# A twelve-stage decoder: layer-norm statistics made in the tail of the stage before, and weights loaded one stage ahead

**Profile.** How to read it: one execution, slowest core, us unless ns; L and a number is a source line. 1 busy time by engine, 2 the same in 40 slices (tenths; PEclk the granted TensorE clock), 3 DMA queues, 4 the chain that set the end, 5 groups by cost and what they waited for, 6 DMA issues and landing times. The chain is left out here.

```text
span 3345.0 us, 48804 instructions
## 1 busy us (share of the span) xinstructions
PE 2945.5 (88%) x18490; PEld 1975.2 (59%) x18490; DVE 1907.8 (57%) x3043; ACT 1454.3 (43%) x2382; POOL 1199.0 (36%) x995
## 2 busy tenths in 40 slices
PE   7879999999999998999998696899686878899877
PEld 6645555545555546878885465899565565344445
DVE  6655665656556655224227774556446758666575
ACT  3334444444444444333324264576432625355554
POOL 0136666666665670000004341566142403121232
PEclk9979999999999998999998797899798989799989
DMA  1100000000000002111100103777201000000000
GB/s 57 54 1 1 1 1 1 1 1 1 1 1 1 1 1 59 51 45 45 51 19 17 36 1 127 212 201 197 69 1 34 2 7 10 2 1 1 1 30 29
DMA packets 117082, 114.51 MB, mean 34 GB/s; under 512 B 22779, under 2 KB 102677, under 8 KB 116853
## 3 DMA queue, kind: packets, MB, share of 16 engines
q1 hardware_dynamic: 103125, 97.66, 9.4%
q0 software_dynamic: 7488, 9.48, 1.6%
q10 hardware_dynamic: 6240, 4.26, 0.4%
HBM read 100.81 MB, written 11.47 MB: 34 GB/s over the span
## 5 line engine op out<-in xcount | busy, mean ns | idle before, releaser
L787 POOL TENSOR_TENSOR acc<-acc,pf 128x512 f32<-128x512 f32 (+1 forms) x448 | 564.2, 1281 | 254.4 <-ACT pf L914 254.3
L971 DVE TENSOR_REDUCE mxa<-ps 128x1 f32<-128x512 f32 x512 | 327.2, 681 | 229.3 <-PE ps L833 227.4
L914 ACT ACTIVATE pf<-ps 128x512 f32<-128x512 f32 x512 | 278.0, 595 | 318.7 <-PE ps L808 293.4
L821 PE MATMUL ps<-pf,v 128*64 128x512 f32 (+1 forms) x1152 | 311.6, 619 | 0.0
L3648 ACT ACTIVATE pT<-ps 128x1024 f32<-128x1024 f32 (+1 forms) x192 | 154.2, 811 | 130.6 <-PE ps L3566 129.9
L3660 DVE TENSOR_REDUCE mx<-ps 128x2 f32<-128x1024 f32 (+1 forms) x192 | 175.1, 952 | 43.1 <-PE ps L3553 36.7
L1168 POOL TENSOR_TENSOR x<-x,ys 128x256 f32<-128x256 f32 x16 | 11.9, 742 | 508.8 <-DVE ys L1373 508.8
L833 PE MATMUL ps<-kH,qH 64*128 64x512 f32 x512 | 158.3, 442 | 23.7 <-DVE mc L979 18.5
L1786 POOL TENSOR_TENSOR e<-e,sm 128x1232 f32<-128x1232 f32 x48 | 108.0, 2249 | 172.5 <-DVE sm L2050 172.5
L2309 PE MATMUL ps<-xT,w1r 128*128 128x128 f32 x1248 | 148.3, 278 | 0.0
L2505 DVE TENSOR_TENSOR w_lo<-w2a,w_hi 128x2048 fp32r<-128x2048 f32 x39 | 89.4, 2293 | 101.6 <-ACT w_hi L2398 101.6
(11 more groups left out here) (558 smaller groups left out, 7379.6 us busy)
## 6 DMA issues: line engine op xcount, KB each, us to landing
w1r<-in_f_w SPq DMA_DIRECT2D x39, 1024.0 KB, 5.3
w_raw<-in_c_h SPq DMA_DIRECT2D x32, 512.0 KB, 3.6
w2a<-in_f_w SPq DMA_DIRECT2D x8, 1024.0 KB, 13.4
w_raw<-in_c_w SPq DMA_DIRECT2D x32, 128.0 KB, 2.3
x<-in_x SPq DMA_DIRECT2D x1, 2048.0 KB, 8.3
moe_rows<-rowbuf ACTq DMA_DIRECT2D x4, 512.0 KB, 7.8
moe_acc<-x ACTq DMA_DIRECT2D x1, 2048.0 KB, 9.5
x<-moe_acc SPq DMA_DIRECT2D x1, 2048.0 KB, 8.2
```

The costliest lines, as they stand in the source:

```text
L787: pool.tensor_tensor(now[0:r, :], now[0:r, :], pf[0:r, n % RING, a, :], ALU.add).then_inc(added.sem, 1)
L821: ins = pe.matmul(g.bk(3)[SIDE[a], :], v[0:r, u // 2 % 2, t, u % 2 * P + a * HD:u % 2 * P + (a + 1) * HD], pf[0:r, n % RING, a, :], start= ...
L914: act.activation(pf[0:r, n % RING, a, :], g.bk(bk.bank[f"s{n}_{a}"])[0:r, :], ACT.Exp, bias=bias)\
L971: dve.tensor_reduce(mxa[:, q % 2, half, a, j:j + 1], g.bk(4 + a), AXX, ALU.max).then_inc(bk.release(f"m{q}_{i}_{a}"), 1)
```

**Starting point.**

| what | value |
|---|---|
| median of 3 runs | 3352.23 us (3350.82 to 3352.44) |
| the profiled execution | 3346.68 us, span 3345.0 us, mean granted TensorE clock 0.941 |
| TensorE matmul busy | 2945.5 us (88%) |
| VectorE busy | 1907.8 us (57%) |
| ScalarE busy | 1454.3 us (43%) |
| GpSimd busy | 1199.0 us (36%) |
| starts of stages in the trace | L1 context attention 1895.1, L1 ffn 2044.0, L2 attention 2384, mask context attention 2578.5, L2 ffn 2705.7, L3 attention 2761.0 (head block 2771.4, scores 2851.6), plain context attention 3179.5, L3 ffn 3310.0 |

**Reference program.**

```python
x = x + _L0_attn_ref(_layernorm(x), ...)                       # gated recurrence
x = x + _L0_xattn_ref(ctx_1024, _layernorm(x), ...)
x = x + _L0_ffn_ref(_layernorm(x), ...)
x = x + _L1_attn_ref(_layernorm(x), ...)                       # linear attention with two decays
x = x + _L1_xattn_ref(ctx_1024, ctx_1024, _layernorm(x), ...)  # 77 context rows, exp feature map
x = x + _L1_ffn_ref(_layernorm(x), ...)                        # 8 experts, the best 2 of each row
x = x + _L2_attn_ref(_layernorm(x), ...)                       # linear attention, a norm of its own behind it
x = x + _L2_xattn_ref(ctx_1024, ctx_1024, _layernorm(x), mask, ...)
x = x + _L2_ffn_ref(_layernorm(x), ...)                        # dense, and 8 gated low-rank parts
x = x + _L3_attn_ref(_layernorm(x), ...)                       # causal, low-rank keys and queries, 16 heads
x = x + _L3_xattn_ref(_layernorm(x), ctx_1024, ctx_1024, ...)
x = x + _L3_ffn_ref(_layernorm(x), L3_ffn_weight)              # x @ sign(weight).T
```

**Modification.** Five parts. Stages before L1 attention are unchanged.

- **Statistics in a tail.** Four helpers, `rows_vector` (bn_stats and the six small operations of tiles a to b), `variance_vector` (the six alone), `inverse_vector` and `root_scalar`, take the place of the ones for all 16 tiles. In the tails of the three context attentions, behind chunk 2's additions, the statistics of tiles 0 to 11 (EARLY = 12) are made, the root at the end of ScalarE's list, the inverse ahead of chunk 3's additions; in L1 attention those of tiles 0 to 7, between the last four additions; in L3 attention and L2 ffn those of tiles 0 to 11.
- **The next stage** makes z of its first chunk at once, and the statistics of the remaining tiles beside it. In the mask context attention, behind L2 attention, all 16 stay where they were.
- **Loads ahead.** `load_ahead` puts the next stage's first loads at the end of SyncE's list: for the exp and mask context attentions, the router (gm, bt, rws), the L2 ffn (gus, w, v), and the L3 ffn (w). In the plain one, the 16 small loads go to the L3 attention's score block, and wk, wq, cT come first.
- **L3's weights.** L2 ffn loads the eight tiles at its start and multiplies them out (`next_weights`) in iteration 0, in banks 5, 6 and 7, into `w3`. L3 attention's first block is gone.
- **Memsets.** Of `qp` and `kp` only the part [..., 3, :] is zeroed (128 x 512 each), at the start of the head block; `v_all` is zeroed at the start of the score block, where TensorE waits for it (`ones_put`) after its first scores.

The diff, cut to its core:

```diff
+def variance_vector(g, dve, a, b, spread, link):
+    bt, bn = g.bt[:, :, a:b], g.bn[:, a:b, :]
...
+    dve.scalar_tensor_tensor(bt[:, 1, :], bt[:, 0, :], D / 4.0, bt[:, 1, :], ALU.mult, ALU.add).then_inc(spread.sem, 1)
+def rows_vector(g, dve, a, b, spread, link):
+    link(moments(g, dve, range(a, b)))
+    variance_vector(g, dve, a, b, spread, link)
+def inverse_vector(g, dve, a, b, rooted, nth, link):
+    dve.wait_ge(*rooted.at(0, nth))
+    link(dve.reciprocal(g.rstd[:, a:b], g.std[:, a:b]))
+def root_scalar(g, act, a, b, spread, rooted, nth):
+    act.wait_ge(*spread.at(0, nth))
+    act.activation(g.std[:, a:b], g.bt[:, 1, a:b], ACT.Sqrt, scale=1.0 / D, bias=g.eps[:, 0:1]).then_inc(rooted.sem, 1)
...
 # stage_l1_attn: VectorE, its last additions
+                        if c == NC - 1:
+                            if j == 0:
+                                moments(g, dve, (4, 5))
+                            elif j == 1:
+                                link(moments(g, dve, (6, 7)))
+                                variance_vector(g, dve, 0, 8, spread, link)
+                            elif j == 2:
+                                inverse_vector(g, dve, 0, 8, rooted, 2, link)
...
 # stage_ctx_attn: ScalarE, its start and its end
-                ln_stats_scalar(g, act, NT, spread, rooted)
-                act.wait_ge(*shift_made.at(0, 1))
-                normalised(0)
+                if ready:
+                    normalised(0)
+                root_scalar(g, act, ready, NT, spread, rooted, 1)
+                if not ready:
+                    normalised(0)
                 turned(0)
...
+                for n in range(2, 3 + twice):
+                    root_scalar(g, act, 0, EARLY, spread, rooted, n)
 # VectorE, its last steps
+                    if output_of(t) == NC - 1:
+                        inverse_vector(g, dve, 0, EARLY, rooted, 2, link)
+                        if twice:
+                            variance_twice(g, dve, 0, EARLY, spread, link)
+                            inverse_twice(g, dve, 0, EARLY, rooted, 3, link)
                     if output_of(t) is not None:
                         for i in range(2):
                             added(output_of(t), i)
+                    if output_of(t) == NC - 2:
+                        dve.wait_ge(*bk.read(f"y1_{NC - 2}", 0))
+                        rows_vector(g, dve, 0, EARLY, spread, link)
...
 # stage_l1_ffn: VectorE
-                ln_twice_vector(g, dve, g.x, NT, spread, rooted, link)
                 for c in range(NC):
...
+                    if c == 0:
+                        rows_vector(g, dve, EARLY, NT, spread, link)
+                    elif c == 1:
+                        inverse_vector(g, dve, EARLY, NT, rooted, 1, link)
+                        variance_twice(g, dve, EARLY, NT, spread, link)
+                    elif c == 2:
+                        inverse_twice(g, dve, EARLY, NT, rooted, 2, link)
...
 # stage_l2_ffn: TensorE, ScalarE, VectorE
+        fills = [("wq", 5), ("wkv", 6), ("wr", 7)]
...
                     if c == 0:
-                        pe.wait_ge(*w_in.at(0, 32))
+                        next_weights()
...
-                ln_stats_scalar(g, act, NT, spread, rooted)
+                root_scalar(g, act, EARLY, NT, spread, rooted, 1)
                 tokens(0)
...
-                            moments(g, dve, [i - 1])
+                            ins = moments(g, dve, [i - 1])
+                            if i == EARLY:
+                                link(ins)
+                                variance_vector(g, dve, 0, EARLY, spread, link)
+                            elif i == NT - 1:
+                                inverse_vector(g, dve, 0, EARLY, rooted, 2, link)
...
-                ln_stats_vector(g, dve, g.x, NT, spread, rooted, link)
                 normalised(0)
+                rows_vector(g, dve, EARLY, NT, spread, link)
                 normalised(1)
+                inverse_vector(g, dve, EARLY, NT, rooted, 1, link)
...
                     if c + 3 < NC:
                         normalised(c + 3)
+                    if c == 0:
+                        next_weights()
...
 # stage_l3_attn: GpSimd, and VectorE at its end
+                    pool.memset(f32(qp[:, :, :, 3, :]), 0.0).then_inc(zeroed.sem, 1)
+                    pool.memset(f32(kp[:, :, :, 3, :]), 0.0).then_inc(zeroed.sem, 1)
...
+                dve.wait_ge(*added.at(0, 2 * (NI // B)))
+                moments(g, dve, range(NT // B))
                 for o in others_in(*every[-1]):
                     other(*o)
+                dve.wait_ge(*added.at(0, 2 * NI - 1))
+                link(moments(g, dve, range(NT // B, EARLY)))
+                variance_vector(g, dve, 0, EARLY, spread, link)
                 other("y", NI - 1, 1, 0)
+                inverse_vector(g, dve, 0, EARLY, rooted, 1, link)
```

More of the change, by code:

```diff
@@ L158, in load, with load_ahead @@
     eng.dma_start(dst, src).then_inc(event.sem, 16)
+def load_ahead(sp, ahead, event):
+    for dst, src in ahead:
+        load(sp, dst[:], src, event)
+    if ahead:
+        sp.wait_ge(*event.at(0, 16 * len(ahead)))
 def opening(g, x):
@@ L1647, in _ @@
                         inverted(c - 1)
+                    if c == NC:
+                        for j in range(TC):
+                            dve.wait_ge(*bk.read(f"y{j}_1", 0))
+                        moments(g, dve, range(4))
                     if c < NC:
@@ L1707, in close_up @@
                                      1.0, None, ALU.mult)
-        first = [(cT, rows(ctxT)), (wk, rows(Wk)), (wq, rows(Wq))]
-        if kind == "exp":
-            first = [(cq, bq), (ck, bk_), (sg, sgn)] + first
-        if kind == "plain":
-            first = [(c[16 * h:16 * h + 16, :], b[32 * (h % 4):32 * (h % 4) + 16, :]) for h in range(8) for c, b in ((cqp, bq), (ckp, bk_))] + first
+        first = [(wk, rows(Wk)), (wq, rows(Wq)), (cT, rows(ctxT))] if kind == "plain" else []
         then = [(wv, rows(Wv))]
@@ L1718, in stage_ctx_attn @@
             then += [(sr, sgn_row)]
-        if kind == "mask":
-            first += [(mi, mask.rearrange("b o (t p) l -> p (b o t) l", p=P))]
         last = [(ro, bo)]
@@ L2224, in _ @@
             def _(sp):
-                load(sp, gm[:], gamma, first_in)
-                load(sp, bt[:], beta, first_in)
-                load(sp, rws[:], rows(rw), first_in)
                 for e in range(E8):
@@ L2978, in _ @@
             def _(sp):
-                load(sp, gus[:], rows(gu), gate_in)
-                load(sp, w[:], rows(W), w_in)
-                load(sp, v[:], V, w_in)
+                for dst, src in ((dq, DQ), (uq, UQ), (kr, KR), (qr, QR), (same, same_head), (nw, norm_w)):
+                    load(sp, dst[:], src, next_in)
+                for dst, src in ((dkv, DKV), (ukv, UKV)):
+                    load(sp, dst[:], rows(src), next_in)
             @block.tensor
@@ L3199, in stage_l3_ffn, with stage_l3_attn @@
         bk.end()
-        for e in (w_in, signed, z_made, stored, g.ev_bn, spread, rooted, step):
+        for e in (signed, z_made, stored, spread, rooted, step):
             e.end()
-def stage_l3_attn(g, DQ, UQ, DKV, UKV, QR, KR, same_head, norm_w, WO, neg):
+def stage_l3_attn(g, nw, w, WO, neg, ahead):
     nc = g.nc
@@ L3511, in _ @@
                 load(sp, wo[:], WO, w_in)
+                load_ahead(sp, ahead, next_in)
             @block.gpsimd
@@ new lines, in program @@
+        with ExitStack() as outer:
+            nw, w3 = g.sb(outer, "nw", [P, 2 * P]), g.sb(outer, "w3", [P, 4 * P])
+            held, loads = ctx_tiles(g, outer, "plain", t["ctxT"], t["k_wq"], t["k_wk"], t["k_bq"], t["k_bk"])
+            with ExitStack() as ffn:
+                w, gus, v = (g.sb(ffn, n, [P, *x]) for n, x in (("w", (KD, D)), ("gus", (KD, t["i_gu"].shape[1])), ("v", (D,))))
+                with ExitStack() as inner:
+                    now, first = ctx_tiles(g, inner, "mask", t["ctxT"], t["h_wq"], t["h_wk"], None, None, mask=t["h_mask"])
+                    stage_l2_attn(g, t["g_wq"], t["g_wk"], t["g_wv"], t["g_bq"], t["g_bk"], t["g_bv"], t["g_wo"], t["g_bo"],
+                                  t["g_gamma"], t["g_beta"], t["causal"], t["same_head"], first)
+                    stage_ctx_attn(g, "mask", now, [(gus, rows(t["i_gu"])), (w, rows(t["i_w"])), (v, t["i_v"])], t["ctxT"],
+                                   t["h_wq"], t["h_wk"], t["h_wv"], t["zero_row"], t["h_wo"], t["h_bo"])
+                stage_l2_ffn(g, w, gus, v, nw, w3, t["j_dq"], t["j_uq"], t["j_dkv"], t["j_ukv"], t["j_qr"], t["j_kr"],
+                             t["same_head"], t["j_nw"])
+            stage_l3_attn(g, nw, w3, t["j_wo"], t["neg"], loads)
+            with ExitStack() as ffn:
+                w = g.sb(ffn, "w", [P, KD, D])
+                stage_ctx_attn(g, "plain", held, [(w, rows(t["l_w"]))], t["ctxT"], t["k_wq"], t["k_wk"], t["k_wv"], t["k_bv"], t["k_wo"], t["k_bo"])
+                stage_l3_ffn(g, w, out)
```

306 lines of the change are left out of this document (157 added, 149 removed).

**Forecast.** The prediction took the seams between stages, where TensorE waits for statistics, weights or loads, as what the change touches. Seam gains of 6.2, 5.9, 1.4, 11.2, 7.4 and 5.2 summed to 37.3 us, giving 3314.9 from 3352.23; range 3303 to 3334.

**Outcome.** New time over old: 0.9887, so faster.

| | us, median | runs | ratio to before, 95% interval |
|---|---|---|---|
| before | 3351.53 | 4 (3348.22 to 3352.44) | |
| the change | 3314.32 | 4 (3311.20 to 3314.46, and one of 5563.47) | 0.9887 (0.987 to 0.9904) |
| forecast | 3314.9, range 3303 to 3334 | | |

The change is 37.2 us faster (1.1%), and 37.3 were forecast. One of those four executions took 5563 us, with most matmuls 1.5 to 1.8 times as long as usual and the same instructions; the kernel before had one of 3862 as well and a variant (e7) one of 9436, so it is not the change's doing, and the ratio leaves it out. The four other executions on record took 3311.20, 3312.18, 3314.18 and 3314.46, median 3313.2, which is 38.3 us less than before.

A forecast was written before the change was run, and what follows sets the result against it.

The forecast's parts named there:

- Steps 1 and 2: Starts of L1 context attention and of the router: early statistics let z begin sooner, −6.2 and −5.9 us.
- The likeliest case: Whole kernel: the forecast's own sum, 3314.9 us, with its own bounds 3308 to 3322; chance 0.56.
- Step 3: Into L2 attention and mask context attention: nothing is made early, 0 us, bounds −0.3 and +0.3.
- Steps 4 and 5: L2 ffn: earlier z and zT, −5.5 us; making L3's weights there delays y0, +3.8; together −1.4.
- Step 6: Into L3 attention: first z −10.4 us, first projection at the upper clock −1.2, memset collision +0.4; together −11.2.
- Step 7: Into plain context attention: small loads gone from the head, keys start 7.5 us sooner, less 0.1 for the tail.
- Step 8: Into L3 ffn: z earlier, root ahead of zT, −5.5 us, tail +0.3; together −5.2.
- A: Router and L3 attention: z blocked by GpSimd, three collisions, +3.6 us, 3318; chance 0.10.
- B: Router and ffn stages: TensorE's clock stays up over shorter pauses, router logits at the upper level, 3305 us; chance 0.14.
- C: Four stage tails: they don't hide the statistics, 5 us each, +20, 3335; chance 0.11.
- D: Later waits, such as L1 ffn gathers or context value weights, take up the gain: about 3349 us; chance 0.06.
- E: L1 ffn: the clock does not rise over the 39 expert tiles, 2.62 us lost each, up to 3417; chance 0.03.

The follow-up runs named there:

- e7: The changed kernel with the sixteen small bias loads back at the head of the plain context attention's load list: 3324.82 us, ratio 0.992 to before.
- e1: The changed kernel run once more, unedited, for an undisturbed profile: 3316.6 us, ratio 0.9899 to before.
- e10: The changed kernel run again, unedited, for a second undisturbed profile: 3311.23 us, ratio 0.9889 to before.
- e6: The changed kernel with all statistics back at the stages' starts, loads, weights and memsets kept as changed: 3340.32 us, ratio 0.9975 to before.
- e3: The changed kernel with ScalarE's root behind the first zT copies in L2 ffn, L3 ffn and the context attentions: 3311.23 us, ratio 0.9882 to before.
- e2: The changed kernel with L3's weights made one iteration earlier in L2 ffn: 3308.27 us, ratio 0.9869 to before.
- e9: The kernel before the change run again, unedited, for a second profile: 3351.17 us, ratio 1.0002.
- e8: The changed kernel with unused TensorE transposes filling pauses in L2 ffn, plain context attention and L3 ffn: 3314.47 us, ratio 0.9897 to before.
- e11: The changed kernel with the edits of e2, e3 and e8 together: 3300.57 us, ratio 0.985 to before.
- e4: The changed kernel with the twelve early bn_stats made twice in the tails of the three context attentions: 3317.21 us, ratio 0.9897 to before.

**Why the prediction was right.**

- **Sum and method.** 3314.9 forecast, 3314.32 measured (3313.2 without the execution of 5563 us); by e1 and e10 the median is 3311 to 3317. Pricing seam by seam, against the wait that ended last in each, held: in the first profiles of both kernels the gains of L1 context attention, L1 ffn, L2 ffn, the weight block, the plain stage and L3 ffn are within 0.8 us of their steps.
- **How much was luck.** The agreement to a few tenths is luck. The spans of the two profiles of each kernel differ by 30.9, 34.6, 36.7 or 40.4 us, by which ones are paired, where 37.3 were forecast. Steps 1 and 2 gave 1.5 more than forecast, while L2 attention, forecast at 0, gave 0.8 to 2.7 back, the time ahead of L1 attention 0.6 to 0.7 and the mask stage 0 to 0.65. The likeliest case's own lower bound doesn't follow from the terms named either: 3314.9 − 3.8 is 3311.1, not 3308.
- **Steps 1 and 2** were each 0.7 to 0.8 too small. In step 1 the first zT came 6.5 earlier in its stage (3.9 behind the start, 10.4 before), not 6.2, and TensorE's transposes took 1.09 rather than 1.97, since the clock was still up behind the shorter pause. In step 2 the second group of z came as computed; with the three loads ahead alone (e6) the router is 1.8 shorter, which I had priced at nothing.
- **Step 3** held for the mask stage (127.2 in e3, e10 and e6; 127.8 in e1). L2 attention was 0.9 and 2.7 longer in the two profiles of the change, yet 193.56 in e3, which has the same instructions there. But nine of the ten profiles with the change's code in that stage were 0.6 or more over both of before, so calling it chance is not shown. In e1 and e10 the extra comes where the clock was at 0.50 for 6.8 us, 81 and 136 us into the stage, at places where neither profile of before has it; what brings it there stays open.
- **Steps 4 and 5.** Together −1.4 forecast, −1.2 and −2.2 measured. Inside, errors cancelled. The gates began 6.3 earlier in their stage rather than 5.5. From there to y0 3.3 were lost rather than 3.8, 2.3 of them in the wait, so that y0 began 3.0 earlier (23.2 behind the start, 26.2 before) and not 1.7. But behind the wait the first four output tiles lost 1.6 (6.97 for 5.41), partly at half the clock, and the sum had no term for that. e2 and e6 put the whole price of the weights at 7.4 and 4.3. That the wait was at the multiplications, and that nothing swallowed it, was right.
- **Step 6**: −10.4 exact for the weight block; the memset's 0.49 about as taken (0.67 in e10). The clock's −1.2 did not come (2.98 and 3.62 for 3.08): this is the term that failed. Its reason was that the output tiles ahead ran at the upper level and the pause was short. They did (6.90 of 6.90 us busy at 1.00 up to 2746.9), the pause was 2.37, and the projection ran at 0.50 all the same. The rest of L3 attention, forecast at −0.8, took 3.5 more in e1 and 0.2 less in e10, by the falls told under e9.
- **Step 7**: −7.2 and −7.3 against −7.4, though −10.0 against the second profile of before; the keys' start moved by 7.2. e6 and e7 show both bounds of the seam, as the opening said.
- **Step 8**: −4.4 against −5.2 (−5.5 between the second profiles). zT came 3.75 behind the start, as computed, but TensorE's second turn (1.94) and first products still ran at half the clock.
- **Rivals.** A: no; the rowbuf z took 1.38 for four beside GpSimd's constants, 1.31 before. Its sign, over 0.5 a tile, was met in L3 (1.23 and 1.41 for two), but the step's own 0.4 already implied 0.57, and the cost came once and not three times. B: the logits stayed at 3.42; but B was half right in kind, since e2 and e8 show that single stretches do keep the clock when the pause ahead is filled, worth 1.8 to 3.3 us of a stage, though in e11's L2 ffn nothing. C: no (e4, and the last reciprocal of L3's tail at 2.01). D and E: no; the stages got shorter by what their seams gave, and the first two expert tiles of the L1 ffn took 6.24 and 3.74 (6.36 and 3.74 before).
- **The two rules.** The rule on the shared port (the Trainium skill, SBUF — State Buffer, "Who interferes with whom") agrees with z's 1.23 for 0.74: z began 0.04 behind the start of a memset of 0.52, and the extra 0.49 is what was left of it. The drain of 1.38 us on top of a table load (the Trainium skill, ScalarE: Activation LUTs, "What ACT_TABLE_LOAD costs") was not seen in any tail here.

**What to carry to other kernels.**

Where stages meet, look at what ends the wait last, and then at what would end it next: in the plain context attention early statistics were worth almost nothing until the loads had come forward as well, while in L1 context attention they gave all of the 7 us and the loads none. Weights made a stage early cost 4 to 7 us until they were put into a pause. A small instruction on a short path (one root ahead of two copies) cost 1.6 us at the start of L2 ffn. And a stage's length in one profile is a sample: the clock's falls move it by 1 to 4 us whatever the edit, so compare stage by stage over two profiles.

**What was not expected of the hardware.**

- The granted clock fell inside a loop that keeps TensorE over 90% busy (three windows at 0.96 in e1, none in e7, the same instructions), and each such fall of 3 to 4 us at 0.50 went with 0.8 to 1.2 us more (3.5 for three in e1 against e7, 1.7 for two in e9). The stage took 407.0 to 413.4 in eleven profiles, e6 left aside.
- In the router TensorE was busy without a gap for 15 us (2045 to 2060 in e1), and the granted clock stayed at 0.50 throughout. In L2 ffn with twelve transposes ahead of its first turn the clock was up for the gates behind them (e8).
- Three executions of some 110 took 0.5 to 6.1 ms longer, with the matmuls themselves slower in the one that has a profile (L861 1101 ns on average, against 619 for the same line in e1). The clock granted was 0.969 in that one, 0.724 in the one of 3862 us and 1.000 in the one of 9436, so it doesn't account for them in common.
